# A language-model tower on one core: VectorE's and ScalarE's order in block 1, the first taps and tanh of the next block, and three steps of the prologue

## The chip, the core and the metric

The kernel runs on one core of a Trainium2 chip. The metric is the device time in microseconds. Before the change it is 1299.39 us, the median of three runs (1298.84 to 1301.94). The core has five engines that work side by side, each through its own list in order: TensorE (PE in the profile, with its weight loads as PEld), VectorE (DVE), ScalarE (ACT), GpSimd (POOL) and SyncE (SP), which only issues DMAs here. They wait for each other by semaphores.

## What is computed

Input: 32 x 256 token ids, a vocabulary of 128, model width 512. Cut to what matters:

```
h  = rms_norm(rms_norm(emb[ids]) @ proj.T)                 # a function of the token id alone
x  = layernorm(h) @ w_in.T ; xi, gate = split(x)           # 1024 channels each
xc = depthwise causal conv of 4 taps over time (xi) + conv_b
h  = h + (silu(xc) * D * silu(gate)) @ w_out.T             # "mix"
q  = clip(round(layernorm(h) @ W1.T / 0.1)) ; a = gelu(0.1 * q)     # 512 -> 2048
h  = h + a @ W2.T                                          # 2048 -> 512
```

Everything up to the convolution's taps depends on a token's id alone, so the kernel makes tables of 128 rows once, and each token then looks its rows up.

## The kernel before

The 8192 tokens are 16 blocks (NB) of 512, and a block is four tiles (TT) of 128 tokens. Blocks are numbered n = 0 to 15. Products that need more precision than f16 are split: a "hi" part is the f16 copy (made by ScalarE), a "lo" part is the rest (made by VectorE, which subtracts the hi part).

**Prologue.** The tables are made and stored to DRAM. For blocks 0 and 1 the taps are not gathered by DMA but looked up by TensorE with one-hot matmuls (`look_up(n, g)`, `look_up_gate(n, g)`, four groups of 256 channels each). VectorE and ScalarE also split ten 128x2048 pieces of the weights (`part_hi(q)` on ScalarE, `part_lo(q)` on VectorE, L745), and ScalarE squares the low halves of the weights (`low_square(c)`, L541). A tiny matmul reduces these squares, VectorE turns the result into a flag (L891, L893, semaphore `low_known`), and TensorE loads it with `value_load` (L1150) to choose between two versions of the blocks' code; with these weights it is the version with two products in the feed-forward part. Block 0 is normalised in the prologue: `layer_stats(0, 0, t)` adds the mix to the residual (L810, semaphore `h1_done`) and takes mean and variance (L813, L815); GpSimd's `layer_rstd` adds epsilon (L450) and takes the power -0.5 (L452); `layer_norm` (L824) normalises; TensorE transposes the tile (`turn_xn`, L978); ScalarE and VectorE write its hi and lo parts (`turned_hi` L574, `turned_lo` L778). `ffn_up(0)` waits for the fourth `turned_lo`.

**Blocks.** TensorE's list is `ffn_up(0)`, then for each n from 1 to 15: `mix(n, 0..3)` (4 x 24 matmuls, L1027), `ffn_down(n-1, 0..3)` (4 x 32, L1069), `ffn_up(n)` (8 pairs of 16, L1051), and `ffn_down(15)` at the end. Its waits inside a block:
- `mix(n, t)` waits for `h1_done` of two tiles before (L1019). `mix(1, 0)` and `mix(1, 1)` don't wait for it; `mix(1, 2)` waits until `layer_stats(1, .., 0)` has read the first of the two pm buffers.
- `ffn_down(b, t)` waits for `py_read`, that is for `finish(b, t-2)` (L1060).
- `ffn_up(n)` waits until all four tiles `xn` are transposed by DMA (L1041), and its pair p for ScalarE's `quantise(n, p-2)` (L1047).

VectorE's list for block n is `conv_and_norm` (statistics and normalisation of block n, `layer_norm`, `xn_lo`, together with the convolution of block m = n+1: `add_taps(m, t)`, three adds L789; `silu` L794; `gate` L800; `h_lo` L804; and `finish(n-1, t)`, L840, which evicts the feed-forward result of the block before and adds the residual), and then `activations` (eight `act_lo`, L834, with `add_taps(n+2, 1)` after the second). ScalarE's is `conv_and_norm` (`h_hi` L590, `tanh` L586, `xn_hi` L596) and `activate` (eight times `quantise` L603, `gelu` L608 and L612). GpSimd gathers rows: `gather_z` (tap 0 into zbuf), `gather_taps` (three taps into tapbuf, each once its buffer has been added: `tap_added`), `gather_gate`, `gather_residual`, all L400, with `layer_rstd(n, t)` between them. SyncE transposes by DMA (`turn_h` L323, `turn_xn` L330) and stores (`store` L334), in one fixed order: turn_h 0, turn_xn 0, turn_h 1, turn_xn 1, 2, 3, store 0, turn_h 2, store 1, turn_h 3, store 2, store 3.

On VectorE, block 1's `conv_and_norm` stands in the same loop as the others; ahead of it stand `add_taps(2, 0)` (in block 0, after p = 5) and `add_taps(2, 1)`.

Of the kernel before, what the change touches and what calls it, by code (L numbers as in the profile page):

```python
# [5 lines left out]
def lm_tower(nc, tap_ids, seq_ids, emb_table, emb_cols, norm_weight, proj_weight, w_in, w_out, conv_w, conv_b, skip_d, w1, w2, out):  # L6
# [29 lines left out]
    with ctx:  # L36
# [314 lines left out]
        def _(pool):  # L351
# [112 lines left out]
            gather_taps(2, 1)  # L464
            gather_taps(2, 2)

            for n in range(1, NB):
                m = n + 1
                conv = m < NB
                more = m + 1 < NB  # L470
                if conv:
                    gather_gate(m, 1)
                layer_rstd(n, 0)
                if conv:
                    gather_z(m, 2)
                layer_rstd(n, 1)
                if conv:
# [22 lines left out]
        def _(act):  # L500
# [162 lines left out]

            def conv_and_norm(n, conv, more):
                m = n + 1
                if conv:
                    h_hi(m, 0)
                    tanh(m, 1)
                xn_hi(n, 0)
                if conv:  # L670
                    h_hi(m, 1)
                xn_hi(n, 1)
                if conv:
                    tanh(m, 2)
                xn_hi(n, 2)
                if conv:
                    h_hi(m, 2)
                xn_hi(n, 3)
                if conv:
                    tanh(m, 3)  # L680
                    h_hi(m, 3)
                if more:
                    tanh(m + 1, 0)

            def activate(n):
                for p in range(NP):
                    quantise(n, p)
                    gelu(n, p)

            conv_and_norm(1, True, True)  # L690
            activate(1)
            with act.Fori(0, NB - 4) as b:
                conv_and_norm(b + 2, True, True)
                activate(b + 2)
            conv_and_norm(NB - 2, True, False)
            activate(NB - 2)
            conv_and_norm(NB - 1, False, False)
            activate(NB - 1)

        @block.vector  # L700
        def _(dve):
# [100 lines left out]
            def h_lo(m, t):  # L802
                dve.wait_ge(h_hi_done, TT * m + t + 1)
                nc.vector.tensor_tensor(hh[:, t % 2, 1, :], zbuf[:, t % 2, :], hh[:, t % 2, 0, :], ALU.subtract).then_inc(h_lo_done, 1)  # L804
# [66 lines left out]
            looked_silu(1, 1)  # L871
            part_lo(2)
            looked_gate(1, 1)
            layer_stats(0, 0, 0)
            part_lo(3)
            layer_norm(0, 0, 0)
            layer_stats(0, 0, 1)
# [32 lines left out]

            add_taps(2, 1)

            def conv_and_norm(n, slot_b, slot_n, conv, more):
# [33 lines left out]
                if conv:  # L947
                    silu(m, 3)
                    gate(m, 3)
                if more:  # L950
                    add_taps(m + 1, 0)
                if conv:
                    h_lo(m, 3)
                finish(b, slot_b, 2)
                finish(b, slot_b, 3)
# [6 lines left out]

            with dve.Fori(0, NB - 3) as b:
                slot_b = dve.snap((b % 2) * TT)
                slot_n = dve.snap(((b + 1) % 2) * TT)
                conv_and_norm(b + 1, slot_b, slot_n, True, True)
                activations(b + 1, True)
            for n in (NB - 2, NB - 1):
# [6 lines left out]
        def _(pe):  # L975
# [167 lines left out]
            turn_xn(2)  # L1143
            look_up(1, 3)
            pe.wait_ge(low_squared, LOW_QUADS)
            pe.wait_ge(h1_done, TT - 1)
            nc.tensor.matmul(pm[0][0:1, 0:LOW_QUADS], ones[:, :], low_sq[:, :], start=True, stop=True).then_inc(low_reduced, 1)
            turn_xn(3)
            pe.wait_ge(low_known, 1)
            no_low = pe.value_load(low_flag[0:1, 0:1], min_val=0, max_val=1)  # L1150
            look_up_gate(1, 3)

# [69 lines left out]
```

## Time and profile before

| | |
|---|---|
| median of the runs | 1299.39 us |
| the profiled execution | 1297.6 us, its span 1295.8 us |
| PE busy | 99% of the span |
| DVE, ACT, POOL busy | 64%, 47%, 38% |
| mean granted TensorE clock | 0.999 |
| start of the first `ffn_up(0)` matmul | 92.04 us |

The page gives busy shares; since the recorded ends of pipelined matmuls are modelled (379 ns for one of 512 columns, though they follow one another every 216 ns), a busy TensorE is read from the starts in the chain and the timelines, not from its durations. In the timelines the figure in square brackets is the time the engine was idle ahead of a row, and what released it. Rows of 1.2 us on VectorE overlap by about 0.1 us, so that a step takes the distance to the next start.

### The profile page before, as it was taken

The page shows a single profiled execution, that of the slowest core. Times are in us where ns is not written, and L with a number is a line of the kernel's source. Part 1 is how long each engine was busy: PE and PEld are TensorE (multiplying, and loading weights), DVE is VectorE, ACT ScalarE, POOL GpSimd, SP SyncE. Part 2 cuts the span into 40 slices and gives each one's busy share as a digit, 9 for nine tenths or more (in the row PEclk, how much of TensorE's full clock was granted, in tenths as well). Part 3 has the DMA queues.
Part 4 walks back from the last instruction along what each step waited for, and adds up shares of the span by engine and source line. Part 5 has one row for each costly group of instructions (what it writes and reads, how often), then busy time and mean ns, then how long its engine had stood idle before and what let it go on. Part 6 is the DMA issues. An engine that isn't in the chain of part 4 may idle for free.

```text
span 1295.8 us, 15928 instructions
## 1 busy us (share of the span) xinstructions
PE 1280.8 (99%) x5879; PEld 578.8 (45%) x5879; DVE 830.3 (64%) x920; ACT 603.4 (47%) x622; POOL 493.9 (38%) x500
## 2 busy tenths in 40 slices
PE   8999899999999999999999999999999999999998
PEld 3444344444444444444444444444444444444444
DVE  4887957667585666758666675866657586663321
ACT  3878254362725427272543727345272634527061
POOL 1132653435455244544524353452525444240100
PEclk9999999999999999999999999999999999999999
DMA  9733994949779495977949597694949869580200
GB/s 375 304 114 128 256 265 114 274 149 244 206 195 269 112 236 188 241 216 180 283 106 254 172 235 227 170 284 110 268 154 243 228 166 247 146 219 0 49 16 34
DMA packets 242414, 248.75 MB, mean 192 GB/s; under 512 B 190675, under 2 KB 190803, under 8 KB 240342
## 3 DMA queue, kind: packets, MB, share of 16 engines
q0 software_dynamic: 45440, 163.60, 41.1%
q1 hardware_dynamic: 196950, 84.85, 29.3%
q8 instruction: 12, 0.20, 0.1%
q14 instruction: 12, 0.10, 0.0%
HBM read 183.63 MB, written 19.67 MB: 157 GB/s over the span
## 4 chain that ended last, share of the span: by engine, by line
PE 89%; DMA 3%; DVE 3%; ACT 2%; issue 1%; POOL 1%; SPq 1%; DVEq 0%; ACTq 0%
PE py L1069 32%; PE pf L1051 32%; PE pm L1027 24%; DMA w1t<-in_L_attn_w_in_dram 1%; DMA h_t<-th 1%; PE pf L1087 1%; ACT a_t L603 1%; ACT act L612 1%; ACT a_t L608 0%; DVE zbuf L789 0%; DVE zbuf L764 0%; ACT h_t L568 0%; SPq L330 0%; DVE zbuf L769 0%; PE pm L989 0%
## 5 line engine op out<-in xcount | busy, mean ns | idle before, releaser
L1051 PE MATMUL pf<-xn_t,w1t 128*128 128x512 f16 x2048 | 444.8, 379 | 0.1
L1069 PE MATMUL py<-w2t,a_t 128*128 128x512 f16 x2048 | 444.6, 379 | 0.0
L1027 PE MATMUL pm<-wot,h_t 128*128 128x512 f16 x1536 | 336.5, 380 | 3.4 <-DVE h L810 3.4
L834 DVE TENSOR_TENSOR a_t<-act,a_t 128x1024 f16<-128x1024 f32 x128 | 156.3, 1224 | 238.2 <-ACT act L612 238.1
L1051 PEld LDWEIGHTS pf<-xn_t,w1t 128*128 128x128 f16 x2048 | 200.3, 98 | 242.0 <-ACT a_t L603 0.8
L1069 PEld LDWEIGHTS py<-w2t,a_t 128*128 128x128 f16 x2048 | 200.4, 98 | 241.6
L789 DVE TENSOR_TENSOR zbuf<-zbuf,tapbuf 128x1024 f32<-128x1024 f32 x168 | 205.5, 1223 | 70.6 <-DMA tapbuf<-tap_rows,ids 66.2
L400 POOL DMA_INDIRECT tapbuf<-tap_rows,ids x168 | 201.8, 1201 | 93.5 <-DVE zbuf L789 51.0
L1027 PEld LDWEIGHTS pm<-wot,h_t 128*128 128x128 f16 x1536 | 150.6, 98 | 185.9 <-DVE h L810 3.9
L586 ACT ACTIVATE th<-zbuf 128x1024 f32<-128x1024 f32 x56 | 59.0, 1053 | 247.8 <-DVE zbuf L789 138.3
L603 ACT ACTIVATE a_t<-pf 128x1024 int16<-128x1024 f32 x128 | 130.6, 1020 | 87.5 <-PE pf L1051 87.4
L400 POOL DMA_INDIRECT gbuf<-gate_rows,ids x56 | 56.0, 1000 | 240.0 <-DVE zbuf L800 232.5
L400 POOL DMA_INDIRECT zbuf<-tap_rows,ids x56 | 63.9, 1142 | 218.6 <-DVE th L804 209.2
L608 ACT ACTIVATE a_t<-a_t 128x1024 f16<-128x1024 int16 x128 | 135.4, 1058 | 4.1
L612 ACT ACTIVATE act<-a_t 128x1024 f32<-128x1024 int16 x128 | 133.3, 1041 | 0.0
L590 ACT ACTIVATE th<-zbuf 128x1024 f16<-128x1024 f32 x56 | 59.2, 1057 | 134.5 <-DVE zbuf L800 134.5
L596 ACT ACTIVATE act<-act 128x512 f16<-128x512 f32 x60 | 37.8, 630 | 156.7 <-DVE act L824 127.8
L400 POOL DMA_INDIRECT resid<-tok_rows,ids x64 | 76.8, 1199 | 42.5 <-DMA ids<-in_x_dram 23.5
L840 DVE SCALAR_TENSOR_TENSOR out_sb<-py,h 128x512 f32<-128x512 f32 x64 | 43.5, 684 | 60.3 <-PE py L1069 47.4
L794 DVE SCALAR_TENSOR_TENSOR zbuf<-th,zbuf 128x1024 f32<-128x1024 f32 x56 | 68.7, 1227 | 13.1 <-ACT th L586 13.1
L800 DVE TENSOR_TENSOR zbuf<-gbuf,zbuf 128x1024 f32<-128x1024 f32 x56 | 68.5, 1223 | 4.4
L804 DVE TENSOR_TENSOR th<-zbuf,th 128x1024 f16<-128x1024 f32 x56 | 68.1, 1217 | 1.1 <-ACT th L590 1.1
(123 smaller groups left out, 513.1 us busy)
## 6 DMA issues: line engine op xcount, KB each, us to landing
out_dram<-out_sb SPq DMA_DIRECT2D x64, 256.0 KB, 5.6
a_t<-in_L_ffn_W_dram SPq DMA_DIRECT2D x6, 1024.0 KB, 7.1
w1t<-in_L_attn_w_in_dram SPq DMA_DIRECT2D x4, 1024.0 KB, 16.4
tapbuf<-tap_rows,ids POOLq DMA_INDIRECT x168, 6.1
h<-in_L_attn_conv_w_dram SPq DMA_DIRECT2D x1, 2048.0 KB, 12.9
a_t<-in_L_attn_w_out_dram SPq DMA_DIRECT2D x2, 1024.0 KB, 24.4
tap_rows<-w2t SPq DMA_DIRECT2D x4, 512.0 KB, 12.1
xn_t<-act SPq DMA_TRANSPOSE x120, 4.2
```

Of the source, the lines that this page charges most:

```text
L400: nc.gpsimd.indirect_dma_start(out=dst, out_offset=None, in_=table, in_offset=bass.IndirectOffsetOnAxis(ap=ids[:, lag, g:g + 1], axis=0)). ...
L603: nc.scalar.activation(quant(p), pf[p % 2][:, :, :], ACT.Copy, scale=QUANT / (S_XN * S_W)).then_inc(quant_done, 1)
L608: nc.scalar.activation(a_t[:, 0, 2 * p:2 * p + 2, :], quant(p), ACT.Gelu_apprx_tanh, scale=1.0 / QUANT).then_inc(gelu_done, 1)
L612: nc.scalar.activation(act32[:, p % 2, :, :], quant(p), ACT.Gelu_apprx_tanh, scale=1.0 / QUANT).then_inc(gelu_done, 1)
L789: nc.vector.tensor_tensor(zt, zt, tapbuf[:, j - 1, :], ALU.add).then_inc(tap_added, 1)
L794: nc.vector.scalar_tensor_tensor(zt, th[:, t % 2, :], 1.0, zt, ALU.add, ALU.mult).then_inc(u_done, 1)
L800: nc.vector.tensor_tensor(zt, gbuf[:, :], zt, ALU.mult).then_inc(h_done, 1)
L804: nc.vector.tensor_tensor(hh[:, t % 2, 1, :], zbuf[:, t % 2, :], hh[:, t % 2, 0, :], ALU.subtract).then_inc(h_lo_done, 1)
L834: nc.vector.tensor_tensor(a_t[:, 1, 2 * p:2 * p + 2, :], act32[:, p % 2, :, :], a_t[:, 0, 2 * p:2 * p + 2, :], ALU.subtract).then_inc(a_lo ...
L1027: mm = nc.tensor.matmul(pm[t % 2][:, :], h_t[:, s, k, t * P:(t + 1) * P], wot[:, w, k, :], start=(k == 0 and s == w), stop=(k == KI - 1 an ...
L1051: mm = nc.tensor.matmul(pf[p % 2][:, j, :], w1t[:, w, k, cols], xn_t[:, s, k, :], start=(k == 0 and w == s), stop=(k == KD - 1 and (w, s) ...
L1069: mm = nc.tensor.matmul(py[t % 2][:, :], a_t[:, s, k, tile], w2t[:, w, k, :], start=(k == 0 and s == w), stop=(k == KF - 1 and (s, w) == p ...
```

## The change

1. **GpSimd.** `gather_taps(2, 2)` no longer stands ahead of the loop but in block 1 after `layer_rstd(1, 1)`; `layer_rstd(1, 0)` stands ahead of `gather_gate(2, 1)`.
2. **VectorE, block 1.** It gets an order of its own: `layer_stats(1, .., 0)` comes first, then silu, gate, `layer_stats` 1, and only then `add_taps(2, 1)`; `finish(0, 0)` comes ahead of `add_taps(2, 2)` and of the fourth `layer_norm`; `h_lo(2, 3)` and `finish(0, 2)` come ahead of `add_taps(3, 0)`.
3. **ScalarE, block 1.** An order of its own that follows VectorE's.
4. **Every other block.** VectorE's `add_taps(m+1, 0)` is moved behind `h_lo(m, 3)` and `finish(b, 2)`; ScalarE's `tanh(m+1, 0)` is moved from the end of `conv_and_norm` to `activate`, behind the gelu of p = 3.
5. **Prologue.** On VectorE `layer_stats(0, 0, 0)` comes ahead of `looked_gate(1, 1)` and `layer_norm(0, 0, 0)` ahead of `part_lo(3)`. On TensorE `look_up(1, 3)` is moved behind the matmul that reduces the squares, and `turn_xn(3)` behind the flag's load.

```diff
@@ GpSimd
-            gather_taps(2, 2)
             for n in range(1, NB):
-                if conv:
+                if n == 1:
+                    layer_rstd(n, 0)
                     gather_gate(m, 1)
-                layer_rstd(n, 0)
-                if conv:
+                    layer_rstd(n, 1)
+                    gather_taps(m, 2)
                     gather_z(m, 2)
-                layer_rstd(n, 1)
+                else:
+                    ...
@@ ScalarE
+            def first_conv_and_norm():
+                h_hi(2, 0)
+                tanh(2, 1)
+                xn_hi(1, 0)
+                h_hi(2, 1)
+                xn_hi(1, 1)
+                xn_hi(1, 2)
+                tanh(2, 2)
+                xn_hi(1, 3)
+                h_hi(2, 2)
+                tanh(2, 3)
+                h_hi(2, 3)
+
-            def conv_and_norm(n, conv, more):
+            def conv_and_norm(n, conv):
                 ...
-                if more:
-                    tanh(m + 1, 0)
-            def activate(n):
+            def activate(n, more):
                 for p in range(NP):
                     quantise(n, p)
                     gelu(n, p)
+                    if more and p == 3:
+                        tanh(n + 2, 0)
@@ VectorE
+            layer_stats(0, 0, 0)
             looked_gate(1, 1)
-            layer_stats(0, 0, 0)
+            layer_norm(0, 0, 0)
             part_lo(3)
-            layer_norm(0, 0, 0)
             layer_stats(0, 0, 1)
...
-            add_taps(2, 1)
+            def first_conv_and_norm():
+                layer_stats(1, TT, 0)
+                silu(2, 0)
+                gate(2, 0)
+                layer_stats(1, TT, 1)
+                add_taps(2, 1)
+                h_lo(2, 0)
+                silu(2, 1)
+                layer_norm(1, TT, 0)
+                layer_stats(1, TT, 2)
+                gate(2, 1)
+                layer_norm(1, TT, 1)
+                xn_lo(1, 0)
+                layer_stats(1, TT, 3)
+                h_lo(2, 1)
+                layer_norm(1, TT, 2)
+                xn_lo(1, 1)
+                finish(0, 0, 0)
+                add_taps(2, 2)
+                layer_norm(1, TT, 3)
+                xn_lo(1, 2)
+                silu(2, 2)
+                gate(2, 2)
+                xn_lo(1, 3)
+                finish(0, 0, 1)
+                h_lo(2, 2)
+                add_taps(2, 3)
+                silu(2, 3)
+                gate(2, 3)
+                h_lo(2, 3)
+                finish(0, 0, 2)
+                add_taps(3, 0)
+                finish(0, 0, 3)
@@ conv_and_norm of the other blocks
                     silu(m, 3)
                     gate(m, 3)
+                    h_lo(m, 3)
+                finish(b, slot_b, 2)
                 if more:
                     add_taps(m + 1, 0)
-                if conv:
-                    h_lo(m, 3)
-                finish(b, slot_b, 2)
                 finish(b, slot_b, 3)
@@ TensorE
             turn_xn(2)
-            look_up(1, 3)
             pe.wait_ge(low_squared, LOW_QUADS)
             pe.wait_ge(h1_done, TT - 1)
             nc.tensor.matmul(pm[0][0:1, 0:LOW_QUADS], ones[:, :], low_sq[:, :], start=True, stop=True).then_inc(low_reduced, 1)
-            turn_xn(3)
+            look_up(1, 3)
             pe.wait_ge(low_known, 1)
             no_low = pe.value_load(low_flag[0:1, 0:1], min_val=0, max_val=1)
+            turn_xn(3)
             look_up_gate(1, 3)
```

## Rows read from the trace of the kernel before

**Rows 1.** The page, its first part: busy time and share of each engine.

```profile
PE 1280.8 (99%) x5879; PEld 578.8 (45%) x5879; DVE 830.3 (64%) x920; ACT 603.4 (47%) x622; POOL 493.9 (38%) x500
```

**Rows 2.** The chain that ended last: start, us, what.

```profile
133.57 12.22 PE pm L1027 x48
145.79 27.63 PE py L1069 x128
...
201.04 20.72 PE pm L1027 x96
...
277.02 15.55 PE pm L1027 x72
...
332.34 20.89 PE pf L1051 x96
```

**Rows 3.** Stretches of 2 us in `mix(1)`: length, busy times, then PEclk, DMA, GB/s.

```profile
133.60:135.60 2.00, 2.00 (x5) 0.67 (x6) 1.49 (x3) 1.35 (x2) 1.28 (x3) 0.51 0.89 272
135.60:137.60 2.00, 2.00 (x7) 0.78 (x6) 2.00 (x3) 0.00 (x0) 0.00 (x0) 0.63 0.89 291
```

**Rows 4.** TensorE's timeline, 55 to 215 us: start, us, line, operation, [idle before].

```profile
69.88 0.66 PE L978 MATMUL py<-ident,act 128*128 128x128 f32 x4 [2.00 <-DVE act L824]
...
91.18 1.03 PE L1113 MATMUL pm<-onehot,out_sb 128*128 128x512 f16 x4 [0.90 <-issue]
...
92.04 27.79 PE L1051 MATMUL pf<-xn_t,w1t 128*128 128x512 f16 x128
...
133.57 12.22 PE L1027 MATMUL pm<-wot,h_t 128*128 128x512 f16 x48 [3.38 <-DVE h L810]
```

**Rows 5.** VectorE's timeline in the prologue.

```profile
63.49 1.22 DVE L769 TENSOR_TENSOR zbuf<-py,zbuf 128x1024 f32<-128x1024 f32 x1
...
66.28 2.26 DVE L745 SCALAR_TENSOR_TENSOR w1t<-a_t,w1t 128x2048 f16<-128x2048 f32 x1
69.27 0.55 DVE L824 TENSOR_SCALAR act<-h,mv,rstd 128x512 f32<-128x512 f32 x1 [0.73 <-POOL rstd L452]
...
89.98 0.14 DVE L893 TENSOR_SCALAR low_flag<-low_sum 1x1 int32<-1x1 f32 x1
...
91.21 0.68 DVE L778 SCALAR_TENSOR_TENSOR xn_t<-pf,xn_t 128x512 f16<-128x512 f32 x1
```

**Rows 6.** GpSimd's timeline, prologue and block 1.

```profile
66.45 2.14 POOL L450 TENSOR_TENSOR veps<-mv,eps_ln 128x1 f32<-128x1 f32 x1 [19.61 <-DVE mv L815]
...
71.56 0.20 POOL L450 TENSOR_TENSOR veps<-mv,eps_ln 128x1 f32<-128x1 f32 x1 [2.32 <-DVE mv L815]
...
131.57 0.93 POOL L400 DMA_INDIRECT tapbuf<-tap_rows,ids  x1 [0.30 <-issue]
...
139.56 1.45 POOL L452 TENSOR_TENSOR rstd<-veps,minus_half 128x1 f32<-128x1 f32 x1
...
144.96 1.68 POOL L400 DMA_INDIRECT zbuf<-tap_rows,ids  x1 [2.78 <-DVE th L804]
```

**Rows 7.** VectorE's timeline in block 1.

```profile
126.58 3.88 DVE L789 TENSOR_TENSOR zbuf<-zbuf,tapbuf 128x1024 f32<-128x1024 f32 x3
130.37 1.22 DVE L794 SCALAR_TENSOR_TENSOR zbuf<-th,zbuf 128x1024 f32<-128x1024 f32 x1
...
136.13 1.22 DVE L804 TENSOR_TENSOR th<-zbuf,th 128x1024 f16<-128x1024 f32 x1
137.26 0.68 DVE L810 SCALAR_TENSOR_TENSOR h<-pm,resid 128x512 f32 x1
...
138.92 0.52 DVE L824 TENSOR_SCALAR act<-h,mv,rstd 128x512 f32 x1
...
142.87 0.68 DVE L829 SCALAR_TENSOR_TENSOR act<-act 128x512 f16<-128x512 f32 x1
```

**Rows 8.** Line L330, the 120 transposes of xn: time from issue to landing.

```profile
DMA to landing us min/median/max: 2.4/4.2/7.4
```

**Rows 9.** ScalarE's timeline, the ends of blocks 1 and 3.

```profile
180.36 1.02 ACT L603 ACTIVATE a_t<-pf 128x1024 int16<-128x1024 f32 x1 [0.40 <-PE pf L1051]
...
330.31 1.06 ACT L586 ACTIVATE th<-zbuf 128x1024 f32<-128x1024 f32 x1 [12.12 <-DMA h_t<-th]
331.27 1.01 ACT L603 ACTIVATE a_t<-pf 128x1024 int16<-128x1024 f32 x1
```

## What the change should do to the time

> **What bounds the kernel now.** I read the page first: TensorE is busy for 99% of the span, every other engine for 64% or less [rows 1]. A row of the page can't say where the last per cent lies, so the chain comes next. It is TensorE's matmuls in one piece after another. From 201.04 to 277.02 lies one block, 75.98 us; 128 matmuls take 27.63 us, so one takes 0.2159 us, and a block's 352 need 75.98 us [rows 2]. So an undisturbed block has no gap, and nothing done to VectorE or ScalarE can shorten it. Gains can only come from places where TensorE is late. There are three.
>
> - `mix(1)`: the feed-forward pair of block 0 ends at 92.04 + 27.79 = 119.83 [rows 4]; 96 matmuls more would end at 119.83 + 20.72 = 140.55. The chain has the next piece at 145.79 [rows 2], so 5.24 us are lost. TensorE stands idle for 3.38 us, released by VectorE's L810 [rows 4]. The rest is clock: the 48 matmuls that follow take 12.22 us where 48 x 0.2159 = 10.36 would do, and the granted clock in the 4 us after the idle time is 0.51 and 0.63 [rows 3], half rate (1.2 GHz) for most of it. That is 1.86 us. 3.38 + 1.86 = 5.24.
> - The prologue: TensorE is idle for 2.00 us ahead of `turn_xn(0)` and 0.90 us ahead of the last gate look-up [rows 4].
> - Block 3: from 277.02 to the end of `ffn_up(3)`, 332.34 + 20.89 = 353.23, are 76.21 us in place of 75.98 [rows 2]: 0.23 us lost. ScalarE's `tanh` had waited for a transposing DMA until 330.31, and the `quantise` behind it started at 331.27 [rows 9].
>
> The floor, with all three gone, is thus some 8 us below the present time.
>
> **Block 1, the idle time (part 2).** What held L810 were `add_taps(2, 1)` (126.58 to 130.37, 3.79 us), silu and gate, all ahead of it; only at 126.58 were they free to start [rows 7]. In the new order L810 starts at 126.58 and ends 0.68 us later, at 127.3. TensorE reaches `mix(1, 2)` at 119.83 + 10.36 = 130.19. Margin 2.9 us; the stall goes, and with it the low clock: **-5.24 us**.
>
> What is late next? TensorE now runs 5.24 us earlier against VectorE, whose work in block 1 is nearly the same. I replay it in the old time scale with these steps: a 1024-wide operation 1.13 to 1.15, one that needs the one before it 1.32, a `layer_stats` 138.92 - 137.26 = 1.66, a triple of taps 3.79, `layer_norm` 0.45, `xn_lo` 0.6 (0.68 less the overlap) [rows 7]. Stats 0 from 126.58, silu, gate to 130.7 (the second `layer_stats` needs `mix(1, 1)`, done at 130.2), stats 1 to 132.4, taps(2,1) to 136.15, h_lo and silu to 138.5, norm 0, stats 2, gate, norm 1, xn_lo 0 to 142.8, stats 3 (its mix ends at 140.55) to 144.5, h_lo(2,1) until 145.7. Now VectorE stops: `layer_norm(1, 2)` needs `layer_rstd(1, 2)`, and GpSimd has it behind `gather_z(2, 3)`, which waits for that h_lo. With VectorE idle I take about 1.2 us for the gather with its wait and 0.93 for the two GpSimd steps: norm 2 at 147.8. xn_lo 1, `finish(0, 0)` and `add_taps(2, 2)` from 149.5. `layer_rstd(1, 3)` stands behind `gather_taps(2, 3)`, which follows the adds: the old triple started at 126.58 and its last gather was issued by 131.57 + 0.93 = 132.50 [rows 6, 7], 5.92 us. So norm 3 comes at 149.5 + 5.92 + 0.93 = 156.4, then xn_lo 2, silu, gate, xn_lo 3 (until 160.5) and `finish(0, 1)` until 161.2.
>
> Two waits of TensorE look at this. `ffn_down(0, 3)` needs `finish(0, 1)` and is reached at 140.55 + 3 x 6.91 = 161.28: a margin of 0.1 us, so this is the next thing to be late, and each further microsecond costs one. `ffn_up(1)` is reached at 168.19 and needs the transposes of tile 3, issued at 160.5: at the median landing of 4.2 us they are there at 164.7, with the slowest of 120 (7.4) at 167.9 [rows 8]. Both just hold; I take **0**, with +3 us as the upper end and 0 as the lower.
>
> GpSimd's moves (part 1) cost nothing by this replay: `gather_taps(2, 2)` waits for adds that end at 136.15, so it is moved with its cause; behind it are `gather_z(2, 2)` and `gather_gate(2, 2)`, needed at 149.5 or later. ScalarE (part 3) only follows.
>
> **The prologue (part 5).** The old first `veps` on GpSimd took 2.14 us, the next one 0.20 [rows 6]. The long one ran from 66.45 to 68.59, and VectorE's `part_lo(3)`, with both inputs in SBUF, from 66.28 to 68.54 [rows 5, 6]. So the small operation stood still until `part_lo(3)` was over. In block 1 the same shows: a `rstd` takes 1.45 us beside VectorE's gate [rows 6]. In the new order `layer_stats(0, 0, 0)` starts where `looked_gate(1, 1)` did, at 63.49 [rows 5], the variance is there 1.7 us later, at 65.2, and what runs on VectorE meanwhile is the gate, one input of which is in PSUM. Then 0.93 us: rstd at 66.2. The gate ends at 66.4, `layer_norm` at 66.9 in place of 69.82. TensorE is at `turn_xn(0)` at 67.88: the 2.00 us are gone. Behind it `part_lo(3)` starts 0.5 us later than before; what follows on VectorE (stats 1, norm 1, `part_lo(4)`) comes about 0.7 us earlier, since two waits vanish.
>
> The Trainium skill states this as a rule ("SBUF — State Buffer", section "SBUF: two separate sides"): VectorE and GpSimd share a pair of ports under an exclusive lock, and a VectorE operation with two SBUF inputs blocks a GpSimd one that reads SBUF. The rows agree. Without the rule, with 2.14 us for the first `veps` as a property of that operation, the layer norm would end at 68.7 and the sum of the prologue would fall to some 0.3 us.
>
> The flag: TensorE comes to everything behind `turn_xn(0)` 2.0 us earlier, and the reduction another 3.45 us earlier, since `look_up(1, 3)` (16 matmuls) no longer stands ahead of it. So by the same replay `low_known` comes near 86.6, before `look_up(1, 3)` ends at 87.5. The load itself isn't in the trace as an operation. Bounds: nothing, if it hides behind the look-up, and 91.18 - (89.98 + 0.14) = 1.06 us from the flag to the next matmul [rows 4, 5]. I take 0.8, being nearest to the idle 0.90 of that row. New behind it is `turn_xn(3)`, which used to run while the flag was made. From its start to `ffn_up(0)` it takes the transposes 0.66 [rows 4], ScalarE's copy of the same 512 columns about 0.6, VectorE's `turned_lo` 0.68 [rows 5] and hand-overs of some 0.2, together 2.15; TensorE fills 0.43 + 0.86 of it with the transposes' issue and the last gate look-up, so 0.85 is idle. Its own work between 67.88 and 92.04 is 24.16 less the two idle times and 0.45 of hand-overs, 20.8 us. 67.9 + 20.8 + 0.1 + 0.8 + 0.8 = 90.4 for `ffn_up(0)` in place of 92.04: **-1.6 us**, from -0.3 (long `veps`) to -2.4 (hidden load).
>
> **Every other block (part 4).** `tanh(m+1, 0)` at p = 3 no longer stands ahead of `quantise`, so block 3's **-0.23 us** comes back. Its 1.06 us now fall among steps that leave ScalarE 0.40 us idle each [rows 9]; the delay is at most 1.06 - 0.40 = 0.66, and TensorE's pair p waits only for `quantise(p-2)`, which leaves 3.45 - 1.02 = 2.43 us. Cost 0. `add_taps(m+1, 0)` behind `h_lo` and `finish(b, 2)` frees these earlier, as the adds wait for gathers; SyncE's transposes and `gather_z(m+1, 1)` start earlier too. Cost 0, cover as in the third rival.
>
> **Sum.** 5.24 + 1.6 + 0.23 = 7.07 us: the profiled span 1295.8 becomes 1288.7, its 1297.6 becomes 1290.5. The median of the runs stands 1.8 us above the profiled execution; I take the difference over to it: 1299.39 - 7.07 = **1292.3 us**, 0.54% less. 0.3% (3.9 us, a bound of 1295.5) is what a measurement of this kernel can tell from no change.
>
> **Rivals.**
> - *The prologue gives nothing* (the 2.14 us are the first `veps`'s own, or the flag's load and `turn_xn(3)` behind it eat the gain). 1299.39 - 5.24 - 0.23 - 0.3 = 1293.6. Against it: VectorE's overlap to 0.05 us. Chance 0.12.
> - *A new wait in block 1.* The replay assumed an idle VectorE under the GpSimd steps at 145.7. Beside busy VectorE the same gather took 1.68 and the rstd 1.45 [rows 6]; if they do here, `finish(0, 1)` is 1.7 us late, TensorE stands 1.6 us in `ffn_down(0, 3)`: 1293.9, and up to 3 us, 1295.3, if a gather lands late as well. Chance 0.16. If it comes to over 3 us, or `xn` of tile 3 lands that late, the clock falls again and the 5.24 us are all back: 1299.39 - 1.83 = 1297.6. Chance 0.07.
> - *Slower.* The earlier transposes of `h_lo(m, 3)` and the earlier `gather_z` share the DMA engines with `gather_taps(m+1, 0)`, and VectorE waits for these adds ahead of `finish(b, 3)` and `act_lo(n, 0)`. ScalarE's third gelu waits for `act_lo(n, 0)`, TensorE for `quantise` 2.43 us behind that. `act_lo(n, 0)` may end 12.4 us after `ffn_up` starts (3.45 x 3 + 2.05, when the third gelu is due); the adds end near its start, and an eviction and one `act_lo` follow them, so they may slip by some 9.7 us, and 2.4 more before TensorE feels it. If they slip by 13 us in each of 12 blocks, each loses 0.9: 1292.3 + 11 = 1303. Against it: the sum of bytes is unchanged. Chance 0.05.
>
> **How the numbers follow.** Forecast 0.60, rivals 0.12, 0.16 + 0.07, 0.05. The range is 1290.4 (load hidden, and timed runs losing more to late tanhs than the profiled one) to 1296.0; outside lie the two last cases and a little. Faster by over 0.3%: 0.60 + 0.12 + 0.13 = 0.85 (some of the second rival's upper end is taken off). Slower: 0.05. Within: 0.10.
>
> **What would show it.** Right: no idle ahead of L1027 near 128 us and a granted clock of 1.00 there; the first `veps` near 0.2 us; `ffn_up(0)` at 90.4; every block 75.98; ScalarE's `tanh` never waiting for a DMA. Wrong: idle ahead of L1069 released by L840 near 160 us, ahead of L1051 released by a DMA, or blocks longer than 75.98. The prediction falls as a whole if the stall in `mix(1)` only changes its releaser.
>
> The Trainium skill bears on the clock's share ("TensorE: Matmul & The Clock Gate", section "What's actually happening"): idleness puts the array to half rate, activity releases it. This case's rows agree (0.51, and back at full rate within the piece); by it a shorter idle than 3.38 us, such as the 2.00 us at 69.88, may cost its own length alone.

## The result, and the profile after the change

The changed kernel took 1307.74 us in the median of 22 runs (1297.94 to 1320.98), the kernel before 1299.47 in as many (1296.87 to 1313.41): a ratio of 1.0043, 95% interval 1.0024 to 1.0062. The ratios here are taken over the fast runs alone, without the changed kernel's 1320.36 and 1320.98, and aren't the quotient of the two medians (1.0064). It is slower, by 0.2 to 0.6%, where 0.54% faster was forecast. A second measurement, the experiment e4 below, gives 1.0012 (0.9983 to 1.0042), which alone can't be told from no change; that the kernel isn't 0.54% faster both show. Its times also scatter over 23 us; the profiled execution is the fastest of them, 1297.94 us with a span of 1296.1. So one trace shows the smallest loss, and a second one is needed for the rest. Each of the 22 runs has a mean granted clock of 0.997 or less; a trace without any loss in block 1 (e11 below) has 1.000. So TensorE's clock fell somewhere in every one of them.

The prologue came out better than forecast. TensorE's timeline in it (the last row shows the idle time and its releaser), then GpSimd's:

```profile
87.26 0.63 PE L1031 MATMUL pf<-ident,act 128*128 128x128 f32 x4
87.73 1.03 PE L1166 MATMUL pm<-onehot,out_sb 128*128 128x512 f16 x4
89.31 4.06 PE L1104 MATMUL pf<-xn_t,w1t 128*128 128x512 f16 x18 [0.55 <-DVE xn_t L797]
```

```profile
65.09 0.19 POOL L450 TENSOR_TENSOR veps<-mv,eps_ln 128x1 f32<-128x1 f32 x1 [20.61 <-DVE mv L834]
```

The first `veps` takes 0.19 us in place of 2.14 [rows 6], and `ffn_up(0)` starts at 89.31 in place of 92.04 [rows 4]. `turn_xn(3)`, at 87.26, runs straight behind the look-up: nothing of the flag's load is seen. The start of `ffn_up(0)` varies between executions, but the two orders don't overlap: 91.02 to 93.89 in the four traces with the old prologue (before, e2, e3, e12), 88.75 to 90.43 in the twelve with the new one.

Block 1, by TensorE's timeline, the whole of it:

```profile
116.94 20.88 PE L1080 MATMUL pm<-wot,h_t 128*128 128x512 f16 x96
137.66 20.88 PE L1122 MATMUL py<-w2t,a_t 128*128 128x512 f16 x96
164.88 8.97 PE L1122 MATMUL py<-w2t,a_t 128*128 128x512 f16 x32 [6.33 <-DVE out_sb L859]
```

The 96 matmuls of `mix(1)` are one row, with no idle time: the stall of [rows 4] is gone. But the fourth tile of `ffn_down(0)` waits 6.33 us for `finish(0, 1)`, and after it TensorE pays for the clock. Stretches of 5 us (PEclk is the third figure from the end):

```profile
160.00:165.00 5.00, 0.12 (x1) 0.13 (x2) 1.47 (x3) 1.58 (x2) 0.00 (x0) 0.69 1.39 114
165.00:170.00 5.00, 5.00 (x15) 1.83 (x15) 4.54 (x4) 0.22 (x1) 3.17 (x3) 0.63 0.95 222
```

The 32 matmuls take 8.97 us where 32 x 0.2159 = 6.91 would do. 6.33 + 2.06 = 8.4 us, and the gains were 5.24 + 2.7 (92.04 - 89.31) + 0.2 = 8.2. That is how the profiled execution comes to the old time. Every later block takes 75.98 us in it.

What the eviction waited for stands in VectorE's and ScalarE's timelines:

```profile
163.53 0.69 DVE L848 SCALAR_TENSOR_TENSOR act<-act 128x512 f16<-128x512 f32 x1 [6.37 <-ACT act L602]
164.14 0.68 DVE L859 SCALAR_TENSOR_TENSOR out_sb<-py,h 128x512 f32<-128x512 f32 x1
```

```profile
149.09 0.63 ACT L602 ACTIVATE act<-act 128x512 f16<-128x512 f32 x1 [8.38 <-DMA xn_t<-act]
...
162.87 0.63 ACT L602 ACTIVATE act<-act 128x512 f16<-128x512 f32 x1 [11.20 <-DMA xn_t<-act]
```

`finish(0, 1)` (L859) stands behind `xn_lo(1, 3)` (L848), that needs `xn_hi(1, 3)` (L602), and that writes over the buffer of tile 1, whose transposes have to land first. They were issued at 148.6 and 149.9, and the second landed 12.9 us later, at 162.8, as the chain of waits shows:

```profile
149.92 12.86 DMA xn_t<-act
```

The times from issue to landing of the transposes of xn issued between 120 and 165 us, before and then after (the view has the landing of four of the eight before and of six after):

```profile
DMA to landing us min/median/max: 3.9/5.1/7.4
```

```profile
DMA to landing us min/median/max: 6.2/10.1/13.1
```

### The profile page after: what moved, and what is told of

Read it like the earlier page. It is cut to its first block, busy times and chain, and to the rows that moved or that the text cites. A ratio compares the mean times of both kernels' runs of the same rounds, so it can differ in the third digit from the quotient of the medians.

```text
span 1296.1 us, 15901 instructions
## 1 busy us (share of the span) xinstructions
PE 1281.3 (99%) x5879; PEld 578.9 (45%) x5879; DVE 829.3 (64%) x920; ACT 600.6 (46%) x622; POOL 490.1 (38%) x500
## 4 chain that ended last, share of the span: by engine, by line
PE 92%; DMA 3%; ACT 2%; DVE 2%; DVEq 0%; issue 0%; SPq 0%; ACTq 0%
PE py L1122 33%; PE pf L1104 32%; PE pm L1080 24%; PE pf L1140 2%; DMA xn_t<-act 2%; DMA w1t<-in_L_attn_w_in_dram 1%; DVE zbuf L808 1%; ACT act L618 1%; ACT a_t L609 1%; ACT a_t L614 0%; DVEq L831 0%; PE py L1166 0%; PE pm L1042 0%; ACT h_t L574 0%; DVE bn L832 0%
## 5 line engine op out<-in xcount | busy, mean ns | idle before, releaser
L400 POOL DMA_INDIRECT tapbuf<-tap_rows,ids x168 | 212.9, 1267 | 203.0 <-DVE zbuf L808 171.2
L859 DVE SCALAR_TENSOR_TENSOR out_sb<-py,h 128x512 f32<-128x512 f32 x64 | 43.8, 685 | 109.8 <-DMA out_dram<-out_sb 61.4
L602 ACT ACTIVATE act<-act 128x512 f16<-128x512 f32 x60 | 37.8, 630 | 164.3 <-DVE act L843 118.3
L400 POOL DMA_INDIRECT resid<-tok_rows,ids x64 | 63.7, 995 | 42.2 <-DMA ids<-in_x_dram 23.1
L823 DVE TENSOR_TENSOR th<-zbuf,th 128x1024 f16<-128x1024 f32 x56 | 68.2, 1218 | 15.7 <-ACT th L596 15.7
L813 DVE SCALAR_TENSOR_TENSOR zbuf<-th,zbuf 128x1024 f32<-128x1024 f32 x56 | 68.7, 1226 | 13.3 <-ACT th L592 13.3
## 6 DMA issues: line engine op xcount, KB each, us to landing
h<-in_L_attn_conv_w_dram SPq DMA_DIRECT2D x1, 2048.0 KB, 12.8
tap_rows<-w2t SPq DMA_DIRECT2D x4, 512.0 KB, 12.2
```

Of the source, the lines that this page charges most:

```text
L400: nc.gpsimd.indirect_dma_start(out=dst, out_offset=None, in_=table, in_offset=bass.IndirectOffsetOnAxis(ap=ids[:, lag, g:g + 1], axis=0)). ...
L813: nc.vector.scalar_tensor_tensor(zt, th[:, t % 2, :], 1.0, zt, ALU.add, ALU.mult).then_inc(u_done, 1)
```

## Experiments

Two theories came first. **A**: the loss sits in block 1. **B**: it sits in the orders of all later blocks. Three kernels with a part of the change each, and a second measurement of the changed kernel, tell them apart. Each time is compared with runs of the kernel before that were taken in the same session (their medians lie between 1299.8 and 1301.5 us), so kernels of different sessions are compared by their ratios.

**Part 5 alone (prologue), e1.**

```diff
+            layer_stats(0, 0, 0)
             looked_gate(1, 1)
-            layer_stats(0, 0, 0)
+            layer_norm(0, 0, 0)
             part_lo(3)
-            layer_norm(0, 0, 0)
```

(and TensorE's two moves)

> Only part 5 of the change (the order in the prologue), the rest as before. Theory A (the loss sits in block 1, where the fourth normalised tile waits for a transposing DMA and the second eviction stands behind it) and theory B (the loss sits in the orders of all later blocks) expect the same here: the first feed-forward matmul at 89.1 us in place of 92.04, the idle 3.38 us of the second mix kept, and 2.9 us off the time, some 1296.5 us.

Measured: 1296.77 us, ratio 0.9977 (0.9958 to 0.9995). As both expected, and more than the 1.6 us that the prediction took for part 5: `ffn_up(0)` starts at 89.19. In its trace two later blocks lose 1.4 and 1.9 us, in an order that is still that of the kernel before. ScalarE's `tanh`, still at its old place ahead of `quantise`, waits for a transpose of h:

```profile
614.68 17.79 DMA h_t<-th
```

```profile
634.57 20.89 PE L1051 MATMUL pf<-xn_t,w1t 128*128 128x512 f16 x96 [1.44 <-ACT a_t L603]
```

**Part 4 alone (later blocks), e2.**

```diff
-                if more:
-                    add_taps(m + 1, 0)
                 if conv:
                     h_lo(m, 3)
                 finish(b, slot_b, 2)
+                if more:
+                    add_taps(m + 1, 0)
```

(and `tanh(m+1, 0)` at p = 3)

> Only part 4 (first taps behind h_lo and the third eviction, tanh at p = 3), in every block, the rest as before. Theory A: within 1 us of before, 1299 us, no idle time of TensorE after block 1. Theory B: this is where the loss comes from; 1305 to 1310 us, with lost time in several blocks.

Measured: 1300.07 us, ratio 1.0008 (0.9987 to 1.0029). B falls. Its trace isn't free of losses: two later blocks lose 0.6 and 0.8 us ahead of `quantise`. There `tanh` no longer waits for a transpose; VectorE waits for gathered taps that land after 12.8 to 16.5 us, with `act_lo` behind it.

**Parts 1 to 3 alone (block 1), e3.** The changed kernel with parts 4 and 5 undone.

> Only parts 1 to 3 (block 1's own orders on GpSimd, VectorE and ScalarE), the rest as before. Theory A: the stall of the second mix (5.2 us with its low clock) is gone and a stall ahead of the fourth tile of the feed-forward down part of block 0, or of the feed-forward up part of block 1, is there in its place, 6 to 20 us with its low clock; 1301 to 1311 us, wider spread than before. Theory B: 5.2 us faster than before, 1294 us.

Measured: 1310.82 us, ratio 1.0077 (1.0048 to 1.0105). A holds: seven runs, all above the median of the kernel before, and 14.4 us lost in block 1 of the profiled one. TensorE's timeline there:

```profile
172.58 9.24 PE L1124 MATMUL py<-w2t,a_t 128*128 128x512 f16 x32 [9.46 <-DVE out_sb L860]
191.19 20.89 PE L1106 MATMUL pf<-xn_t,w1t 128*128 128x512 f16 x96 [2.46 <-ACT a_t L609]
```

Its trace loses 6.3 us more in four later blocks, although their order is that of the kernel before; in the three largest cases `tanh` waits for a transpose of h that lands after 17.6 to 18.4 us, as in e1.

**The changed kernel again, e4.**

> The changed kernel once more, for a second trace. Theory A: its time, whatever it is, is the time of an undisturbed kernel (1288 us of span) plus what TensorE loses between 150 and 210 us, and each later block takes 75.98 us. Theory B: later blocks take longer than 75.98 us whenever the time is above 1300 us.

Measured: 1304.8 us, ratio 1.0012 (0.9983 to 1.0042), its trace 1307.9 us of span. Both were half right: most of the loss is in block 1, but one later block is longer too. TensorE's timeline:

```profile
165.40 8.64 PE L1122 MATMUL py<-w2t,a_t 128*128 128x512 f16 x32 [6.97 <-DVE out_sb L859]
...
200.88 3.63 PE L1104 MATMUL pf<-xn_t,w1t 128*128 128x512 f16 x16 [2.67 <-ACT a_t L609]
...
587.54 5.74 PE L1104 MATMUL pf<-xn_t,w1t 128*128 128x512 f16 x16 [6.62 <-ACT a_t L609]
```

Block 1 loses 8.7 us in the down part again and 2.8 in the up part; one later block loses 8.9. The chain of waits before 587.54 shows what that one is:

```profile
545.90 16.57 DMA tapbuf<-tap_rows,ids
...
564.08 18.92 DMA tapbuf<-tap_rows,ids
```

Two gathers that landed after 16.6 and 18.9 us, and VectorE waiting for each with the `act_lo` of that block behind it. So A holds for the part that both traces of the changed kernel have; the rest has another place here, VectorE's waits for gathers of the next block ahead of `act_lo`.

The next four ask what makes the transposes late.

**finish(0, 1) ahead of xn_lo(1, 3), e5.**

```diff
                 gate(2, 2)
-                xn_lo(1, 3)
                 finish(0, 0, 1)
+                xn_lo(1, 3)
```

> The changed kernel with finish(0, 1) moved ahead of xn_lo(1, 3) in block 1. Theory A1 (the eviction is only the messenger: the transposes of the normalised tiles land late, and TensorE meets them one stage on): the idle time ahead of the fourth tile of the down part is gone, and TensorE stands ahead of the up part of block 1 in its place, 4 to 8 us from the third tile's DMA and its low clock; 1296 to 1303 us. Theory A2 (the eviction's place is the whole loss): 8.4 us less than the changed kernel, no new idle time, below 1292 us.

Measured: 1307.02 us, ratio 1.0037 (1.0014 to 1.0059).

```profile
166.57 7.07 PE L1104 MATMUL pf<-xn_t,w1t 128*128 128x512 f16 x32 [1.01 <-DMA xn_t<-act]
174.42 10.53 PE L1104 MATMUL pf<-xn_t,w1t 128*128 128x512 f16 x48 [0.78 <-ACT a_t L609]
188.62 8.46 PE L1104 MATMUL pf<-xn_t,w1t 128*128 128x512 f16 x32 [3.67 <-ACT a_t L609]
201.83 5.23 PE L1104 MATMUL pf<-xn_t,w1t 128*128 128x512 f16 x16 [4.75 <-ACT a_t L609]
```

A2 falls. The eviction's wait is gone, and 14.1 us are lost behind it (from 137.51 the up part would end at 192.8, and `mix(2)` starts at 206.90). A1 had the stage, not the mix, and its range ended at 1303: only some 1.4 us are the transposes, the rest is `quantise`, held up through `act_lo` by the adds of block 3's first two tiles, whose rows landed after 13.8 and 12.3 us.

**Fewer gathered rows in two tiles, e6.** In GpSimd's `gather_taps`, for tiles (2, 2) and (2, 3), `out=tapbuf[0:32, j - 1, :]` with `ids[0:32, j, g:g + 1]`.

> The changed kernel with the tap gathers of tiles (2, 2) and (2, 3) cut to 32 of 128 rows (the convolution of those two tiles lacks taps in the other rows). Theory A1 with contention by the gathers: the slowest transpose of the normalised tiles in block 1 lands within 8 us of its issue in place of 13, TensorE's idle time ahead of the fourth tile of the down part falls from 6.3 to below 2 us, the time by 5 to 8 us. Rival (the transposes hold each other up in their own queue, whatever the gathers do): landings of 9 to 13 us and the idle time of 6 to 7 us stay.

Measured: 1304.28 us, ratio 1.0018 (0.9995 to 1.0041). The landings of xn's transposes, 120 to 165 us:

```profile
DMA to landing us min/median/max: 2.4/4.2/5.7
```

So the gathers are what makes them late, and the wait for `finish(0, 1)` is gone. The loss isn't: the up part of block 1 loses 12.2 us, again by block 3's taps (16.3 and 12.0 us to landing), and the expected gain of 5 to 8 us didn't come.

**Another order of block 1, e7.** Part 5 kept, parts 1 and 4 not; on VectorE `layer_stats` 0, then `add_taps(2, 1)` at once, `layer_stats` 1 behind the gate, and the order of before from there with both evictions earlier; ScalarE follows.

> The kernel before with part 5 and another order of block 1: layer_stats 0 first, then add_taps(2, 1) at once, so that GpSimd gathers tile (2, 2) early as in the kernel before, and finish(0, 1) ahead of xn_lo(1, 3). If the stall of the second mix can be had without the pile of DMAs: no idle time in block 1, 8.1 us less than before, 1291 to 1293 us. If TensorE's being 5 us earlier in block 1 is enough to bring the pile, whatever the order: idle time of 3 us or more ahead of the down or the up part, 1296 us or more.

Measured: 1305.67 us, ratio 1.0047 (1.0016 to 1.0079). Nothing is lost in the down part, 12.9 us in the up part, most of it in one wait:

```profile
182.88 18.92 PE L1096 MATMUL pf<-xn_t,w1t 128*128 128x512 f16 x80 [10.24 <-ACT a_t L603]
```

It isn't the order of the change alone that costs; another one without the stall of the mix pays elsewhere. Here too the rows of block 3's first tiles are late, by the chain 13.3 and 17.1 us.

**Transposes of xn tile 1 ahead of h tile 1 on SyncE, in block 1, e8.**

> The changed kernel with the transposes of xn tile 1 ahead of those of h tile 1 on SyncE in block 1. If the queue holds them up: xn tile 1 is issued at 146.3 in place of 148.6 and 149.9 and lands some 4 us or more sooner, the idle time ahead of the fourth tile of the down part falls from 6.3 to about 2 us. If it is the load of the gathers: landing as late as before, at 160 or later, and the same idle time.

Measured: 1311.7 us, ratio 1.0098 (1.0061 to 1.0134). For the wait that it was made for, the first branch came true: the transposes of tile 1 were issued before the gathers of tile (2, 3) and had landed by 156, and TensorE waits 0.60 us in place of 6.3.

```profile
160.28 7.08 PE L1126 MATMUL py<-w2t,a_t 128*128 128x512 f16 x32 [0.60 <-DVE out_sb L863]
```

Then it waits 2.77 us for a transpose and 7.12 us for `quantise`, behind a store of an output tile that took 18.1 us to land and held the eviction up. 14.4 us are lost in all, and the median (of six runs) is the longest of the study.

From here there was **theory C**: block 1 has more DMA work than a steady block. Stretches of the kernel before, of the changed one, and a steady block of the kernel before (the last two figures are the DMA share and GB/s):

```profile
117.00:201.00 84.00, 80.62 (x367) 36.04 (x365) 58.99 (x64) 38.46 (x40) 42.55 (x38) 0.98 0.88 225
...
201.00:277.00 76.00, 76.00 (x354) 34.42 (x352) 51.10 (x57) 35.08 (x36) 34.48 (x32) 1.00 0.78 208
```

```profile
117.00:201.00 84.00, 77.67 (x351) 34.49 (x350) 55.76 (x61) 33.66 (x36) 42.36 (x38) 0.96 0.94 225
```

225 x 84 = 18.9 MB before and after, against 208 x 76 = 15.8 MB. The difference is in the gathers of taps, 18 in block 1 and 12 in a steady block: they run from where the looked-up blocks end to where the steady ones stand, two tiles ahead. All 18.9 MB fall into the 81.2 us of block 1 itself:

```profile
119.83:201.04 81.21, 77.83 (x354) 34.77 (x352) 56.31 (x62) 36.02 (x37) 41.69 (x38) 0.98 0.91 233
```

Take TensorE's losses away and they have 76 us in place of 81 before and 84 after.

Neither figure says that the engines are at a ceiling. Ahead of the stall of the changed kernel they moved 334 GB/s for 5 us, well above the 249 that 18.9 MB in 76 us need, and in the 5 us of the stall (the row 160:165 above) 114 GB/s at a higher busy share, 1.39:

```profile
155.00:160.00 5.00, 3.55 (x17) 1.40 (x15) 2.05 (x2) 0.00 (x0) 1.00 (x1) 1.00 1.06 334
```

**The other order with late adds, e9.** As e7, with tanh at p = 3 and, in every block:

```diff
-                if more:
-                    add_taps(m + 1, 0)
...
                     if more and p == 1:
+                        add_taps(n + 2, 0)
+                    elif more and p == 5:
                         add_taps(n + 2, 1)
```

> The order of e7_other_order with tanh at p = 3, and in every block the adds of the next block's tile 0 after act_lo 1 and those of tile 1 after act_lo 5, so that VectorE never stands in front of act_lo for a gather of the next block. Theory C (in block 1 the DMA engines carry 18.9 MB in the time for 15.8; what is late is whatever VectorE waits for in its order, and TensorE is hit through act_lo and quantise): the idle time of 10 us in the up part is gone, at most 2 us are lost in block 1, 1289 to 1292 us. If the DMA work itself sets the length of block 1, whatever the order: 6 us or more are still lost there, 1297 us or more.

Measured: 1293.25 us, ratio 0.9968 (0.9942 to 0.9994), the fastest kernel of the study that lacks nothing, faster than the changed kernel and, just beyond the interval, than the kernel before. But the twelve runs are two groups: seven from 1289.64 to 1293.52, five from 1301.65 to 1305.2, the profiled one (1302.0) among these:

```profile
172.77 19.72 PE L1094 MATMUL pf<-xn_t,w1t 128*128 128x512 f16 x80 [7.06 <-DMA xn_t<-act]
```

The profiled run loses 12.1 us in block 1. Behind the row shown, which waits for a transpose that took 15.7 us, comes a wait for an eviction that a store of 14.4 us held up. No run of the first group has a trace, but their spans go down to 1287.8 us and six of the seven have a mean clock of 1.000. So the same 18.9 MB can pass in 76 us with next to nothing lost: the first group fits C, the second the rival, and the DMA work alone doesn't set the length.

**The changed kernel with late adds, e10.**

> The changed kernel with the same late adds in every block. Theory C: the idle time ahead of the fourth tile of the down part stays (its cause, the transposes behind the gathers of tiles (2, 2) and (2, 3), isn't touched), 8.4 us lost, and nothing is lost in the up parts; 1296 to 1298 us with a narrow spread, in place of 1304.8. If DMA work sets the length: as the changed kernel, 1305 us.

Measured: 1297.43 us, ratio 0.9978 (0.996 to 0.9995), from 1291.65 to 1302.0. As C said: 7.8 us lost ahead of and in the fourth tile of the down part, nothing elsewhere in its trace, and the scatter of the changed kernel halved.

What late adds do in the steady blocks shows beyond this run. Between 300 and 1150 us every kernel here moves 205 to 209 GB/s, but the rows of the residual, a gather of GpSimd's between the taps, land at very different times. In the kernel before, the changed one and e10, in this order:

```profile
resid<-tok_rows,ids POOLq DMA_INDIRECT x48, 5.9
```

```profile
resid<-tok_rows,ids POOLq DMA_INDIRECT x48, 13.1
```

```profile
resid<-tok_rows,ids POOLq DMA_INDIRECT x48, 3.8
```

The last figure is the median in us. It goes with the place of the next block's adds in all sixteen traces (e2 and e12 differ in nothing else): 5.7 to 6.4 us at the old place (before, e1, e3, e7), 11.7 to 14.0 where part 4 put them, 3.8 with late adds (e9, e10, e12, e13, e14). TensorE is busy for all 850 us in the five traces with late adds, and idle for 0.1 to 4.6 us in the four with the old place and for 0 to 6.6 us in the seven with part 4.

**Fewer rows in four tiles, e11.** As e6, for tiles (2, 2) to (3, 1).

> The changed kernel with the tap gathers of tiles (2, 2), (2, 3), (3, 0) and (3, 1) cut to 32 of 128 rows (those four tiles lack taps in the other rows): the DMA load of block 1 falls by 4 x 3 x 0.39 = 4.7 MB of 18.9. Theory C and the theory that DMA work sets the length agree: no idle time in block 1, every gain of the prediction is there, span 1288 us, 1290 us. If neither holds and the orders themselves are what costs: a loss in block 1 of 5 us or more stays.

Measured: 1293.92 us in the median, ratio 0.9963 (0.9939 to 0.9988). The profiled run took 1289.95:

```profile
117.00:201.00 84.00, 84.00 (x391) 38.08 (x390) 61.76 (x67) 39.61 (x42) 41.07 (x39) 1.00 0.70 169
```

169 x 84 = 14.2 MB, 4.7 less, and less than in a steady block. TensorE is busy through block 1, the clock is full, the span is 1288.1 us: with less to gather the changed order brings what the prediction had summed (1288.7). Three of twelve runs were at 1302 to 1304 even so; no trace shows why.

**The kernel before with late adds, e12.**

> The kernel before with tanh at p = 3 and the late adds in every block. Theory C: the idle 3.38 us of the second mix and its low clock stay, the losses from late DMAs in the up parts, which the kernel before has in some of its executions, are gone: 1297.5 us with a narrow spread, where before has 1300. Otherwise: 1300 us.

Measured: 1298.69 us, ratio 0.9987 (0.997 to 1.0003): eleven runs from 1297.04 to 1299.23, two at 1304 and 1307. The narrow group is as expected, the gain not clear of the noise. The profiled run is the slowest, with a wait of 6.15 us for `finish(0, 1)`, behind a transpose of 15.8 us: even the old order can be hit there.

**Gathers of taps (2, 3) after xn tile 1 has landed**, on e9 (this is e13) and on e10 (e14):

```diff
                 layer_rstd(n, 2)
+                if n == 1:
+                    layer_rstd(n, 3)
+                    pool.wait_ge(xn_turned[1], 32)
+                    gather_taps(m, 3)
```

> e9_other_late with the gathers of taps (2, 3) held back on GpSimd until the transposes of xn tile 1 have landed, and layer_rstd(1, 3) ahead of them. If the gathers of tile (2, 3) are what the late transposes in block 1 share the engines with: the transposes of xn in block 1 land within 8 us, nothing is lost ahead of the up part, and the second group of e9's runs at 1302 us is gone: 1290 to 1292 us. If it is another load (z, gates, residuals, the transposes of h): landings over 12 us and runs at 1302 us stay as in e9.

> e10_after_late (the changed kernel with late adds) with the same edit. If the gathers of tile (2, 3) make the transposes late: TensorE's idle time ahead of the fourth tile of the down part falls from 5.3 to below 2 us, 1290 to 1292 us. Otherwise 1297 us as e10.

Measured: 1301.08 us, ratio 0.9994 (0.9973 to 1.0015), and 1299.81 us, ratio 0.9984 (0.9962 to 1.0006). By the intervals neither can be told from the kernel it starts from (0.9942 to 0.9994 and 0.996 to 0.9995). But e9's first group is gone: the lowest run of e13 is 1297.59, where seven of e9's twelve are below 1294.

In e14 TensorE no longer waits in the down part. The transpose of tile 1 that took 12.86 us in the changed kernel takes this long:

```profile
149.36 4.77 DMA xn_t<-act
```

Its timeline, though, and the chain of waits before that row:

```profile
177.33 23.01 PE L1108 MATMUL pf<-xn_t,w1t 128*128 128x512 f16 x96 [5.53 <-ACT a_t L614]
```

```profile
158.43 15.60 DMA gbuf<-gate_rows,ids
```

So it is the gathers of (2, 3) that hold these transposes up. Put behind them, they are late themselves, the gate's rows land 15.6 us after their issue, and 7.8 us are lost one stage on: what e10 lost in the other place.

In e13 the transposes land after 6.7 to 8.4 us, as its first branch had it, and cost TensorE 0.76 us. But 10.9 us are lost in block 1, most of it here:

```profile
181.82 15.34 PE L1099 MATMUL pf<-xn_t,w1t 128*128 128x512 f16 x64 [7.87 <-ACT a_t L608]
```

In these two kernels the loss moved and didn't shrink.

## Why the prediction was wrong

- **Part 2's gain, 5.24 us: right.** `layer_stats` 0 ends before TensorE comes, the idle time and the low clock are gone.
- **Part 5, 1.6 us: right in its mechanism, too small.** It measured 92.04 - 89.31 = 2.7. The mis-sized term is the flag's load: 0.8 was taken, none is seen (the flag is made by 86.24, `turn_xn(3)` starts at 87.26). The other 0.3 is the idle time ahead of `ffn_up(0)`, 0.55 in place of 0.85. The shared port and `part_lo(3)` came out as the rows had it; the rule of the Trainium skill cited there ("SBUF — State Buffer", section "SBUF: two separate sides") is borne out by the 0.19 us.
- **"Both just hold; I take 0": the step that failed.** The replay of VectorE and GpSimd was good to a fraction of a microsecond up to there: its 145.7 for the end of h_lo(2, 1) becomes 143.0 with the prologue's 2.7 taken off, and 142.9 was measured; its 156.4 for norm 3 becomes 153.7, and 153.54 was measured. But it took the landings of the transposes from the old trace (4.2 median, 7.4 at most, [rows 8]), where they had other loads beside them, and it left out that ScalarE's `xn_hi(1, 2)` and `(1, 3)` wait for landings too, with `xn_lo(1, 3)` and `finish(0, 1)` behind them. The landings measured 10.1 in the median and 13.1 at most, so `xn_hi(1, 3)` came at 162.87, and a margin of 0.1 us became 6.33 us of idle time and 2.06 at the low clock, 8.4 lost where 0 was taken.
- **The upper end, +3, was worked out from one late wait.** No estimate of the DMA work in block 1 was made. The trace of before has 18.9 MB and a DMA share of 0.91 over block 1's 81.2 us; 0.91 x 81.2 / 76 = 0.97 with the stall gone, against 0.78 in the steady block behind it. That would have been a warning, not a forecast, as e9's first group shows. The rival "a new wait in block 1" with all the gain lost (1297.6, chance 0.07) has the time of the profiled execution, 1297.94, but in part by luck: its slow GpSimd steps beside a busy VectorE didn't come (norm 3 was on time), its loss was 5.24 in place of 8.4, its gain in the prologue 1.6 in place of 2.7, and it sets a median against the fastest of 22 runs. The median is another 10 us above it.
- **Part 4, -0.23 us and cost 0: its mechanism is right, "cost 0" isn't.** ScalarE's tanh no longer waits for a transpose, as forecast: in the kernel before it does so 12 times, and such waits cost TensorE 3.4 us in e1. But VectorE's wait for the taps stands ahead of `act_lo`, now behind gathers that land later (7.8 us in the median against 6.2, between 300 and 1150 us). The rival "slower" named this, with 0.9 us in each of 12 blocks; it came as 8.9 us in one block of e4 and not at all in the first trace. "The sum of bytes is unchanged", the argument against it, was true and didn't help. Alone the part can't be told from no change, 1.0008 (0.9987 to 1.0029). With late adds in its place the changed kernel goes from 1.0043 and 1.0012 to 0.9978.
- **The clock: right in the main.** 6.33 us of idle time cost another 2.06 us at the low clock, beside 1.86 after 3.38 [rows 4]; gaps of 0.55, 1.0 and 1.9 us cost nothing but their length, as the prediction supposed. In e3 a gap of 2.46 us cost nothing more either, while behind one of 2.27 us the next 96 matmuls took 22.58 us in place of 20.89, at a granted clock of 0.66 and then 0.53.

What stays open: why some runs of one kernel have transposes, gathers or stores that take 15 us and more and others don't (e9's two groups, three runs of e11), and which loads besides the gathers of (2, 3) are behind the late ones. Fewer bytes in block 1 and late adds go with fewer losses; no kernel is free of slower runs.

## What to carry to other kernels

Before a stall of the bounding engine is removed, look at the transfers of that stage: their bytes over the time that is left, and every wait for a landing on the engines behind it, here ScalarE's. A stall can be the slack in which a transfer-heavy stage finishes, and without it the same microseconds can come back at whatever wait is next, here an eviction, then a gate, then an activation. The bytes alone decide nothing: at the same rate the same gather landed after 3.8, 5.9 or 13.1 us, depending on where the adds stood that free its neighbours' buffers. A landing time from the trace of before holds for the loads beside it then, not for those which the new order puts there. Keep waits for the next block's data behind everything that the bounding engine needs from this one: with late adds no trace lost anything between 300 and 1150 us, and the changed kernel's times drew together. And take a second trace of the kernel before: its runs differ by up to 16.5 us, and a single one hid what its late transposes cost.

## What the runs showed of the hardware

A transpose by DMA of one f16 part of a 128x512 tile landed in 2.4 us at best (the kernel before, e6), 4 to 7 in block 1 of the kernel before, 12.9 beside the gathers of taps (2, 3) in the changed kernel, 4.8 with these held back (e14), and up to 17.1 in e9. In block 1 or in single later blocks, transfers of every kind took 14 to 19 us: gathers of taps (18.9, e4), gate rows (15.6, e14), transposes of h (18.4, e3), stores (18.1, e8). In the steady blocks, at 205 to 209 GB/s in every kernel, the median landing of the residual's rows was 3.8, 5.7 to 6.4 or 11.7 to 14.0 us by the place of VectorE's adds. A GpSimd operation on one column took 0.19 us, and 2.14 where VectorE ran an operation with two SBUF inputs of 2.26 us at the same time. Loading the flag into TensorE's sequencer cost no visible time when the flag was made 1.0 us before the next matmul was due.
